# Local attention scores from separate queries and keys of 64 rows, two query blocks at once

**Profiler page.** The page is one execution under the profiler, slowest core; times in us unless marked ns, Lnnn a source line. Parts: engine busy times, 40 slices in busy tenths (PEclk is TensorE's granted clock), DMA queues, the critical chain, the costliest instruction groups (busy, mean ns, idle before and its releaser), DMA issues. The chain is left out here.

```text
span 490.6 us, 11322 instructions; the slowest of 8 cores (483.7 to 490.6 us)
## 1 busy us (share of the span) xinstructions
PE 404.2 (82%) x3669; PEld 284.6 (58%) x3669; DVE 242.2 (49%) x665; ACT 248.8 (51%) x892; POOL 145.4 (30%) x163
## 2 busy tenths in 40 slices
PE   3996389989997997997778089859879989899786
PEld 3974266657885665655566034346664656666665
DVE  2206536696355556769762634445253235442242
ACT  1233546888865585686822034644265366653022
POOL 5112003674524254356530100322020012321010
PEclk8699758999997997899989669967999999999979
DMA  5740011213033636020000000000000000000000
GB/s 159 128 141 1 1 45 43 56 43 79 23 90 61 171 103 159 23 66 3 0 2 1 0 1 1 2 1 1 1 3 1 1 3 3 3 1 3 21 1 21
DMA packets 20520, 18.01 MB, mean 37 GB/s; under 512 B 7536, under 2 KB 15536, under 8 KB 20208
## 3 DMA queue, kind: packets, MB, share of 16 engines
q1 hardware_dynamic: 17584, 13.10, 10.8%
q10 hardware_dynamic: 2880, 4.19, 2.9%
HBM read 7.32 MB, written 2.62 MB: 20 GB/s over the span
## 5 line engine op out<-in xcount | busy, mean ns | idle before, releaser
L1407 POOL TENSOR_TENSOR latent_p<-latent_p,latent_rinv 128x1024 f32<-128x1024 f32 (+1 forms) x48 | 76.8, 1615 | 101.3 <-DVE latent_rinv L1276 101.3
L1351 ACT ACTIVATE latent_p<-bank,latent_nmax 128x128 f32<-128x128 f32 (+3 forms) x128 | 67.4, 543 | 27.3 <-DVE latent_nmax L1271 26.6
L1271 DVE TENSOR_REDUCE latent_nmax<-bank 128x1 f32<-128x384 f32 (+3 forms) x88 | 55.6, 637 | 34.5 <-PE bank L1483 34.2
L1481 PE MATMUL bank<-latent_stack,q_stack 128*128 128x128 f32 (+3 forms) x128 | 54.3, 472 | 10.3 <-DVE lat L1255 6.9
L1855 ACT ACTIVATE local_p<-bank,local_nmax 128x65 f32<-128x65 f32 x128 | 38.7, 319 | 29.5 <-DVE local_nmax L1761 29.3
L1493 PE MATMUL bank<-ident,latent_p 128*128 128x128 f32 x320 | 48.2, 293 | 5.5 <-POOL latent_p L1407 2.3
L1493 PEld LDWEIGHTS bank<-ident,latent_p 128*128 128x128 f32 x320 | 37.9, 151 | 9.5 <-issue 9.4
L1717 POOL TENSOR_TENSOR local_p<-local_p,local_rinv 128x256 f32<-128x256 f32 x32 | 19.4, 618 | 73.4 <-DVE local_rinv L1766 73.4
L1359 ACT COPY latent_pT<-bank 128x512 f32<-128x512 f32 x56 | 32.7, 600 | 15.7 <-PE bank L1493 15.2
L1481 PEld LDWEIGHTS bank<-latent_stack,q_stack 128*128 128x128 f32 x128 | 27.8, 220 | 20.4 <-issue 19.8
L359 PE MATMUL bank<-expert_w,moe_xnT 128*128 128x512 f32 x64 | 35.2, 637 | 5.1 <-ACT moe_wT L329 2.4
(11 more groups left out here) (230 smaller groups left out, 729.9 us busy)
## 6 DMA issues: line engine op xcount, KB each, us to landing
q_stack<-q_high SPq DMA_DIRECT2D x56, 64.0 KB, 2.0
q_stack<-q_low SPq DMA_DIRECT2D x56, 64.0 KB, 2.0
wqkv<-in_L_attn_w_qkv SPq DMA_DIRECT2D x3, 512.0 KB
products_per_g<-fold_buf ACTq DMA_DIRECT2D x1, 1024.0 KB, 6.0
T<-products_per_g ACTq DMA_DIRECT2D x1, 1024.0 KB, 7.9
products_per_h<-fold_buf ACTq DMA_DIRECT2D x1, 1024.0 KB, 5.3
x_res<-in_L_attn_x_bld SPq DMA_DIRECT2D x2, 256.0 KB, 3.9
expert_w<-in_L_ffn_expert_w SPq DMA_DIRECT2D x1, 512.0 KB, 9.4
```

Of the source, the lines that this page charges most:

```text
L1271: nc.vector.tensor_reduce(self.nmax[:, u % 2, j0:j1], self.scored(u, beat), AX.X, ALU.max, negate=True).then_inc(self.mx.sem, 1)
L1351: nc.scalar.activation(self.p[:, u % self.PBUFS, j, 0:n], self.scored(u, beat)[:, j - j0, :], ACT.Exp, bias=self.nmax[:, u % 2, j:j + 1], ...
L1407: nc.gpsimd.tensor_tensor(pu, pu, bc(self.rinv[:, u % 4, :], 2, end - start), ALU.mult).then_inc(self.normed.sem, 1)
L1481: nc.tensor.matmul(bank[:, j - j0, :], self.qS[:, (b * NG + g) % 2, j, qb * P:(qb + 1) * P], self.latS[:, b, 0:(qb + 1) * P], start=True, ...
```

**Old kernel.**

- Time, median of 3 (lowest, highest): 492.4 us (492.04, 494.88)
- Profiled execution: its own time: 492.16 us
- Profiled execution: span of its slowest core (all cores): 490.6 us (483.7 to 490.6)
- Busy: TensorE, its weight loads: 404.2 us (82%), 284.6 us (58%)
- Busy: VectorE, ScalarE, GpSimd: 242.2 us, 248.8 us, 145.4 us
- Granted TensorE clock, slowest core: 0.906
- First local projection, last score product (start): 283.7 us, 439.7 us

**Reference program.**

```python
x = x + 0.5 * L0_ffn(layernorm(x))      # gated experts ("moe")
x = x + L0_attn(layernorm(x))           # causal attention over a latent ("latent")
x = x + 0.5 * L0_ffn(layernorm(x))      # "moe"
x = x + 0.5 * L1_ffn(layernorm(x))      # prototypes, top 2 of 32 ("proto")
x = x + L1_attn(layernorm(x))           # the block of the change ("local")
x = x + 0.5 * L1_ffn(layernorm(x))      # "proto"

def L1_attn(x):                          # 16 heads of 64
    q, k, v = split(x @ w_qkv)           # the first token is set apart
    q = q * 64 ** -0.5
    # tokens 1.. in rows of 16; a query sees the first token and the rows
    # around its own, later tokens masked
    sim = einsum('bhnid,bhnjd->bhnij', qw, kw); mask; attn = softmax(sim)
    attn = einsum('gh,bhnij->bgnij', w_th, attn)
    out = einsum('bhnij,bhnjd->bhnid', attn, vw)
    return concat(v of the first token, out) @ w_out + b_out
```

**Change tried.** Query and key weights of the local stage are no longer folded: `Wqk1` takes them as loaded, and GpSimd scales the query half once. A projection job makes queries and keys of two heads (64 rows each) for half of the sequence, 256 + 256 columns, into one tile `qk`; the first sequence's second half is projected inside the steps. Scores of two query blocks are issued together, their matmuls taking turns between rows 0 to 63 and 64 to 127, which swaps neighbouring heads of the second block; its attention product writes them back in order in two matmuls. `rows_per_h` gets its own tile, and the slot tables and dummy matmuls of most stages have other numbers.

```diff
@@ class Weights @@
-    GROUPS = (("T", 0, 0), ("T", 1, 0), ("T", 0, 4), ("T", 1, 4), ("QK", 0, 0), ("QK", 1, 0), ("T", 2, 0), ("QK", 0, 4),
-              ("QK", 1, 4), ("T", 2, 4), ("VO", 0, 0), ("VO", 1, 0), ("VO", 0, 4), ("VO", 1, 4), ("first", 0, 0))
+    GROUPS = (("T", 0, 0), ("T", 0, 4), ("VO", 0, 0), ("VO", 1, 0), ("VO", 0, 4), ("VO", 1, 4), ("first", 0, 0))
...
+                nc.gpsimd.tensor_scalar(m.Wqk1[:, 0, :, :], m.Wqk1[:, 0, :, :], HD ** -0.5, None, ALU.mult).then_inc(self.scaled.sem, 1)
@@ class Local @@
-    NPJ = H + 2
+    HALF = L // 2
+    NPJ = 2 * (NC + 1)
...
-    NORM_STEP, PER_STEP = 4, 8
+    NORM_STEP, PER_STEP = 4, (5, 4)
...
-    SIDE = (91, 130)
+    SIDE = (84, 131)
...
-    PE_SCORE, PE_TURN, PE_ATTEND, PE_OUT, PE_PROJECT = (0, 4), 6, 13, 9, (3, 5, 5, 5, 7, 11, 12, 13)
-    ACT_EXP, ACT_BACK, ACT_Z, ACT_PROJECT = (3, 13), 9, (13, 13), (2, 5, 6, 6, 12, 12, 15, 15)
-    DVE_MAX, DVE_INVERT, DVE_BACK, DVE_Z, DVE_ADD, DVE_PROJECT = (0, 12), (15, 15), 7, (10, 15), 13, (3, 3, 7, 8, 9, 11, 11, 14)
-    POOL_NORMALISE = (15, 15)
+    PE_SCORE, PE_TURN, PE_ATTEND, PE_OUT, PE_PROJECT = 0, 7, 11, 9, (0, 5, 5, 5, 5)
+    ACT_EXP, ACT_BACK, ACT_Z, ACT_PROJECT = (2, 12), 7, (12, 13), (3, 4, 6, 6, 15)
+    DVE_MAX, DVE_INVERT, DVE_BACK, DVE_Z, DVE_ADD, DVE_PROJECT = (0, 5), (10, 13), 7, (5, 15), 12, (0, 5, 7, 9, 15)
+    POOL_NORMALISE = (12, 14)
@@ Local.tensor, project @@
-            if n < H:
-                last = nc.tensor.matmul(bank, m.Wqk1[:, n, :], self.xnT[:, b, QW:QW + L], start=True, stop=True)
+            if c < NC:
+                tokens = slice(QW + half * self.HALF, QW + (half + 1) * self.HALF)
+                nc.tensor.matmul(bank[:, 0:self.HALF], m.Wqk1[:, 0, c, :], self.xnT[:, b, tokens], start=True, stop=True)
+                if n == 0:
+                    pe.wait_ge(self.keys.sem, self.keys.at(b, 1))
+                own = self.kwin[:, b, half * NW // 2:(half + 1) * NW // 2, QW:self.KEYS]
+                last = nc.tensor.matmul(bank[:, self.HALF:L].rearrange("p (w k) -> p w k", k=QW), m.Wqk1[:, 1, c, :], own, start=True, stop=True)
@@ Local.tensor, score @@
-            for g in range(NG):
-                for j in range(HG):
-                    last = nc.tensor.matmul(out[j * QW:(j + 1) * QW, g * KW + 1 - odd:(g + 1) * KW - odd],
-                                            self.qT[:, b, g * HG + j, w * QW:(w + 1) * QW], self.kwin[:, b, w, :],
-                                            start=False, stop=(g == NG - 1), skip_group_check=True)
-            last.then_inc(self.scores.sem, 1)
+            for i in range(2):
+                if v:
+
+                    pe.wait_ge(self.exp.sem, self.exp.at(2 * (v - 1) + i))
+                nc.tensor.matmul(self.psS[i][:, 0:NG * KW], m.identb[:, :], m.window[:, min(w + i, 1), i:i + NG * KW],
+                                 start=True, stop=False, skip_group_check=True)
+            for g in range(NG):
+                for i in range(2):
+                    at = w + i
+                    for j in range(HG):
+                        c, s = divmod(g * HG + (j ^ i), 2)
+                        rows = slice(s * HD, (s + 1) * HD)
+                        last = nc.tensor.matmul(self.psS[i][j * QW:(j + 1) * QW, g * KW + 1 - i:(g + 1) * KW - i],
+                                                self.qk[rows, b, c, 0, (at + 1) * QW:(at + 2) * QW], self.qk[rows, b, c, 1, at * QW:at * QW + self.KEYS],
+                                                start=False, stop=(g == NG - 1), skip_group_check=True)
+                    if g == NG - 1:
+                        last.then_inc(self.scores.sem, 1)
@@ Local.tensor, attend @@
-                nc.tensor.matmul(bank, self.xwin[k, b, w // 2, :], self.pT[k, v % self.TBUFS, :], start=True, stop=True).then_inc(self.z.sem, 1)
+                z, pT = bank, self.pT[k, v % self.TBUFS, :]
+                if w % 2:
+                    z, pT = [t.rearrange("p (c s q) -> p c s q", s=2, q=QW) for t in (z, pT)]
+                    nc.tensor.matmul(z[:, :, 0, :], self.xwin[k, b, w // 2, :], pT[:, :, 1, :], start=True, stop=True)
+                    z, pT = z[:, :, 1, :], pT[:, :, 0, :]
+                nc.tensor.matmul(z, self.xwin[k, b, w // 2, :], pT, start=True, stop=True).then_inc(self.z.sem, 1)
```

More of the change, by code:

```diff
@@ L189 @@
     TICKS = 65
-    WARM = (0, 4, 2, 0)
-    LOW_AT, HIGH_AT, LOW_OUT, HIGH_OUT, PAIR_AT, ADD_AT = (26, 42, 50, 56), (30, 39, 45, 54), (28, 44, 52, 57), (34, 41, 46, 55), (42, 44, 55, 57), (54, 56, 61, 61)
+    WARM = (1, 2, 0, 2)
+    LOW_AT, HIGH_AT, LOW_OUT, HIGH_OUT, PAIR_AT, ADD_AT = (27, 41, 52, 56), (34, 40, 47, 54), (29, 46, 53, 57), (34, 40, 47, 56), (41, 43, 56, 57), (57, 57, 62, 62)
     def __init__(self, nc, sb, m):
@@ L411 @@
     LAST = 2 * NB - 1
-    WARM, WARM_NORM = 14, 10
-    WEIGH_AT, DOWN_AT, TURN_AT, BACK_AT, UP_AT = (43, 46, 49, 61), (26, 46, 51, 58), (49, 55, 59, 59), (52, 54, 58, 63), (59, 61, 62, 62)
+    WARM, WARM_NORM = 15, 15
+    WEIGH_AT, DOWN_AT, TURN_AT, BACK_AT, UP_AT = (42, 46, 47, 59), (29, 46, 50, 57), (49, 53, 58, 61), (45, 57, 61, 63), (60, 62, 62, 62)
     def __init__(self, nc, sb, m):
@@ L646 @@
 class Prepare:
-    PE_AT = (17, 18, 19, 22, 29, 30, 33, 38, 42, 56, 65)
-    WARM_FIRST, WARM = 8, (6, 0, 3, 0, 3, 6, 0, 0, 8, 2, 5)
-    ACT_AT = (22, 22, 23, 25, 35, 36, 36, 49, 51, 55, 60)
+    PE_AT = (17, 19, 21, 21, 30, 32, 33, 39, 42, 53, 61)
+    WARM_FIRST, WARM = 9, (5, 3, 4, 0, 0, 6, 8, 0, 3, 0, 2)
+    ACT_AT = (18, 27, 28, 28, 31, 36, 36, 49, 57, 58, 65)
     def __init__(self, nc, m, a, latent, weights):
@@ L890, in __init__ @@
         s = lambda name, per=1: Signal(nc, "weights_" + name, per)
-        self.wqkv = sb("wqkv", [P, 3, NC, P])
+        self.wv = sb("wv", [P, NC, P])
         self.wo1 = sb("wo1", [P, NC, D])
-        self.T1 = sb("T1", [P, 3, NC, P])
+        self.T1 = sb("T1", [P, NC, P])
         self.loaded, self.made, self.copied = s("loaded"), s("made", len(self.GROUPS)), s("copied", len(self.GROUPS))
+        self.scaled = s("query_weights_scaled")
     def loads(self, a):
         m = self.m
-        loads = [(self.wqkv[:, w, :, :].rearrange("p c n -> p (c n)"), a["w_qkv"][:, w * H * HD:(w + 1) * H * HD]) for w in range(3)]
+        parts = (m.Wqk1[:, 0, :, :], m.Wqk1[:, 1, :, :], self.wv[:, :, :])
+        loads = [(t.rearrange("p c n -> p (c n)"), a["w_qkv"][:, w * H * HD:(w + 1) * H * HD]) for w, t in enumerate(parts)]
         loads += [
@@ L909, in needs @@
         kind, w, q = self.GROUPS[n]
-        if kind == "QK":
-            return 1 + max(self.GROUPS.index(("T", i, q)) for i in (0, 1))
         if kind == "VO":
-            return 1 + self.GROUPS.index(("T", 2, q))
-        return 1 + self.GROUPS.index(("T", 2, 4)) if kind == "first" else 0
+            return 1 + self.GROUPS.index(("T", 0, q))
+        return 1 + self.GROUPS.index(("T", 0, 4)) if kind == "first" else 0
     def vector(self, dve):
@@ L919, in pool, with tick @@
     def pool(self, pool):
-        return lambda use, b, t: None
+        nc, m = self.nc, self.m
+        def tick(use, b, t):
+            if t == 0:
+                pool.wait_ge(self.loaded.sem, 16 * self.n_loads)
+                nc.gpsimd.tensor_scalar(m.Wqk1[:, 0, :, :], m.Wqk1[:, 0, :, :], HD ** -0.5, None, ALU.mult).then_inc(self.scaled.sem, 1)
+        return tick
     def scalar(self, act):
@@ L934, in tick @@
             if kind == "T":
[L935 to L938, removed]
+                nc.scalar.copy(self.T1[:, q:q + 4, :], bank.rearrange("p (c n) -> p c n", n=P)).then_inc(self.copied.sem, 1)
             elif kind == "VO":
@@ L963, in tick @@
                 for j in range(4):
[L964 to L967, removed]
+                    last = nc.tensor.transpose(bank[:, j * P:(j + 1) * P], self.wv[:, q + j, :], m.ident[:, :])
             elif kind == "VO":
                 for j in range(4):
-                    last = nc.tensor.matmul(bank[:, j * D:(j + 1) * D], self.T1[k, 2, q + j, :], self.wo1[k, q + j, :], start=True, stop=True)
+                    last = nc.tensor.matmul(bank[:, j * D:(j + 1) * D], self.T1[k, q + j, :], self.wo1[k, q + j, :], start=True, stop=True)
             else:
                 for c in range(NC):
-                    last = nc.tensor.matmul(bank[:, 0:D], self.T1[:, 2, c, :], self.wo1[:, c, :], start=(c == 0), stop=(c == NC - 1))
+                    last = nc.tensor.matmul(bank[:, 0:D], self.T1[:, c, :], self.wo1[:, c, :], start=(c == 0), stop=(c == NC - 1))
             last.then_inc(self.made.sem, 1)
@@ L1102 @@
     PROLOGUE = 16
[L1103 to L1108, removed]
+    WARM = (3, 4)
+    FIRST_STEPS, SWITCH = 8, 21
+    SIDE = (87, 95, 128)
+    PE_SCORE, PE_TURN_A, PE_TURN_B, PE_ATTEND, PE_PROJECT, PE_OUT = (0, 1, 4, 5), 0, 4, 3, 3, 7
+    ACT_EXP, ACT_COPY_A, ACT_COPY_B, ACT_Z, ACT_RAISE = (2, 4, 5, 6), 0, 5, 2, 5
+    DVE_MAX, DVE_COPY_A, DVE_COPY_B, DVE_LOWER, DVE_INVERT, DVE_ADD = (0, 3, 5, 6), 2, 7, 5, 0, 0
```

(79 more changed lines are left out.)

5 lines of the change are left out of this document (2 added, 3 removed).

**Estimate beforehand.** The prediction took TensorE to bound the kernel where the change acts. Its terms, 4 + 2 + 6 - 1 = 11 us gained, gave 481 us, range 472 to 489 us.

**Effect.** The kernel now needs 3.0% less time.

The changed kernel takes 478.1 us (median of 4 runs, 477.0 to 479.0) beside 493.4 us for the kernel before on the same chip: ratio 0.9696, 95% interval 0.9664 to 0.9728, 15 us less. Timed again later, in one of the two sessions of the experiments, it took 481.9 us beside 492.0 us, ratio 0.9766 (0.9717 to 0.9816). In some executions a few neighbouring cores have a lower clock than the others (0.81 on two cores from about 417 us on in the profiled execution of that second timing), and the time of the slowest core contains it; so beside the times I give the span of the middle core of each run ("middle core"; the median over the runs): 488.2 us before in both sessions of the experiments, 474.2 us for the changed kernel both times.

The account below looks back on a forecast made before the run.

Parts of the forecast that it names:

- the fold: Stage before the local one: dropping 16 of 24 transposes, 32 small-product records and copies, about 7 us of TensorE, gains 4 us.
- the projections: Local stage: half of the first sequence's query and key work moves into steps where TensorE has idle time, gaining 2 us.
- the scores: Local steps: two blocks of 64-row products overlap in the array's halves; 9 us if fully, counted as 6 us.
- the split attention product: Local steps: the second block's attention matmul becomes two, 16 times, adding some 1 us in all.
- the tables: Changed slot and dummy-matmul numbers outside the terms of the sum, counted as zero.
- GpSimd's scaling: Stage before the local one: GpSimd gets one scaling of 1,024 columns, counted as nothing.

**Why the prediction was right in time and wrong in its parts.**

The time, 478.1 us, lies in the range of 472 to 489 us around the 481 us that were forecast, and the direction is right. The sum was 4 us for the fold, 2 us for the projections, 6 us for the scores, less 1 us for the split attention product, and nothing for the tables. The work brought about half of its 11 us, the tables that were left out of the sum brought the rest: that the total came out near is luck.

**The step that failed: the other tables were counted as zero.** They are the largest single cause. The kernel before with nothing changed but the slot tables and dummy matmuls of the expert, prototype, preparation and latent stages took 483.8 us beside 492.0 us (ratio 0.9818, 0.9777 to 0.986); the span of its middle core (the median of the eight) fell from 488.2 to 480.4 us, 7.8 of the 14.0 us that the whole change brings. The changed kernel with those tables set back lost 9.4 us. Part of what they do is the clock: around the old work a core spends 43.9 us at half clock ahead of the local stage instead of 58.9 us, and is 8.3 us sooner there. About 3 us of this is not the clock, for one core of the kernel before had only 45.3 us at half clock and still came 3 us later than cores with the new tables and 44 us. One place: from 187 us on TensorE waited 2.52 us for the input of a side transposition, was busy for 6.00 us of 10, and ran the next 10 us at 0.53 of its clock; with the new tables the wait is 0.96 us and the clock stays at 1.00. The wait is on all eight cores, and what follows it is 10 us at half clock on five of them, 14 on one, 3 on two; so the wait alone doesn't set the length. The profile before showed that clock in its slices, and the prediction didn't ask where TensorE idled ahead of each drop. Which of the table entries, or whether slots or dummy matmuls, do most of this was not tried.

**The work of the change** is worth 4.6 us with the old tables and 6.2 us with the new ones, not 11 us. It includes the local stage's own slot tables, which were not timed apart. Where it falls depends on the other tables. With the old ones the local stage starts 4.2 us sooner (278.1 instead of 282.3 us) and is 2.6 us shorter; with the new ones it starts 1.7 us later (275.7 instead of 274.0 us) and is 7.7 us shorter (164.9 instead of 172.6 us). So the 4 us for the fold came true only with the old tables, and the 7 us for scores, projections and attention product only with the new ones.

- *Scores, 6 us.* The mechanism was that two blocks run in the two halves of the array at once. A pair did go from 1.60 to 1.12 us, 7.7 us for 16 pairs. But with the blocks one after the other a pair still took 1.25 us, and the middle core was at 472.8 us, no later than the changed kernel's 474.2 us. So the blocks needn't run at once; most of the gain comes with 64-row products of one block, whose neighbouring heads lie in different halves, and with the masks in a row. Whether two halves at work at once make these products short stays open, as no run kept them in one half. That TensorE's time in the scores reaches the end was shown in reverse: 0.55 us of dummy matmuls ahead of each pair, 8.8 us in all, made the local stage 6.9 us longer and the middle core 8.3 us later. The size is about right; of the reason, two blocks at once are not needed, and two halves at once are not shown.
- *Projections by halves, 2 us.* With all of them ahead of the first scores the middle core was 7.3 us later. In the local stage it cost 1 us on three cores, which had 17 us at half clock, and 5.5 us on the five which had 29 us (21.6 us in the changed kernel). The idle time of TensorE was there to fill, as was said; that the time at half clock moves too was left out.
- *The fold, 4 us.* Putting it back cost 3.8 us on the middle core, but the first local projection came only 1.5 us later, and as much lies in a wait that putting it back brought in: TensorE waited 3.58 us for GpSimd's scaling, where the changed kernel waits 2.19 us for something else. So this run doesn't price the fold. With the new tables the old work reaches the local stage at 274.0 us, the new work at 275.7 us, though it has 7 us less for TensorE. It spends 57.0 us at half clock instead of 43.9 us, but the clock can't be the only reason: the one core of the new work with 44.3 us at half clock also arrives at 274.0 us. Why the missing fold gains nothing there stays open.
- *GpSimd's scaling, counted as nothing,* takes 2.8 us in the middle of the latent stage, and the next normalisation starts right behind it (102.51 + 2.77 = 105.28 us, it starts at 105.26 us). It holds up the first transposition when the fold is put back behind it. What it costs at the end in the changed kernel was not tried.
- *The split attention product, minus 1 us.* It costs next to nothing. The four records of two blocks took 1.06 us before (406.34 to 407.40 us), the six of the changed kernel 1.07 us (376.78 to 377.85 us), and where it was longer mostly 1.15 and 1.16 us; that is 0.2 us for 16 pairs.

```profile
406.34 1.13 PE L1971 MATMUL bank<-local_pT,xwin 64*128 64x512 f32 x4
407.40 0.28 PE L1940 MATMUL bank<-window,identb 128*128 128x260 bf16 x1
```

```profile
376.78 0.69 PE L1992 MATMUL bank<-local_pT,xwin 64*128 64x512 f32 x1
376.79 0.70 PE L1990 MATMUL bank<-local_pT,xwin 64*128 64x256 f32 x2
377.31 0.60 PE L1992 MATMUL bank<-local_pT,xwin 64*128 64x512 f32 x3
377.85 0.40 PE L1951 MATMUL bank<-window,identb 128*128 128x260 bf16 x2
```

Taken back one by one, the tables, the fold and the projections cost 9.4, 3.8 and 7.3 us, and the padding that undoes the scores 8.3 us: 28.8 us for a change that brings 14.0. So the pieces aren't independent. Each also changes where the stretches at half clock fall, and the tables of the changed kernel may fit exactly this order of work; neither was tried apart. The square of old and new work with old and new tables is the fair account: 7.8 us for the tables and 4.6 us for the work, each alone, and 1.6 us more for both, which is within the spread of the runs (middle cores of 472.9 to 475.4 us for one and the same kernel).

**What to carry to other kernels.**

When TensorE's granted clock isn't 1 in the slices, look for its idle time ahead of each drop before costing any work: one wait of 2.5 us in front of an instruction that stood too early in its order was followed by 10 us at half clock on five of eight cores. New slot tables are a change of their own and are to be timed alone, around the old work and around the new. And a part that is put back alone into a finely placed schedule shows what it, its displacement and any wait that comes in with it cost, not its share of the gain; a square of two factors tells that.

**What was not expected of the hardware.**

- Within one execution the cores of the same program fall in two groups, which differ in the clock: with all projections first, three cores took 472.1 to 472.5 us at a clock of 0.920 to 0.921, and four of the others 481.1 to 482.7 us at 0.894 to 0.904. The reported time is that of the slowest, so it follows the worst placed core.
- 64 f32 records of 64 columns and 64 rows pass in 368.90 - 368.11 = 0.79 us, 12 ns each, where 32 records of 128 rows took 0.58 us, 18 ns each, with the same 64 columns and the same four column groups.
- Less work for TensorE ahead of the local stage (7 us less) went with more time at half clock (57.0 us against 43.9 us) and no earlier arrival (275.7 against 274.0 us), and on a core with 44.3 us at half clock the arrival was no earlier either (274.0 us).
- The same wait of 2.5 us, at the same instruction of all eight cores, is followed by anything from 3 to 14 us at half clock.
